# A state-space convolution and a low-rank feed-forward layer: generation reordered, mean and low-rank term as full-height matmuls, last output turned to token rows

### What is the reference?

```python
def _layernorm(x, axis=-1, eps=1e-5):
    m = jnp.mean(x, axis=axis, keepdims=True)
    v = jnp.var(x, axis=axis, keepdims=True)
    return (x - m) / jnp.sqrt(v + eps)
# attn: K = S4 kernel of length 4096 from (Lambda, p, q, Vc, Ct, Bp, step):
#   at_roots = c * (k00 - k01 / (1 + k11) * k10), Cauchy sums at 4096 roots of unity
#   y = causal convolution of u with K along the feature axis, + D[0] * u
# ffn: W_eff = U_top*relu(S_top*alpha+beta) @ Vh_top + U_tail*S_tail @ Vh_tail
#              + U_tail_r*S_tail_r*relu(D) @ R @ Vh_tail_r ; x @ W_eff.T + bias
x = L0_attn_u                       # (8, 2048, 4096)
x = _layernorm(x + attn(x))
x = _layernorm(x + ffn(x))
```

### Which lines change?

Generation: the constants come in two loads, the tangent table goes by another queue, and the loads of u wait for it. The two right-hand-side columns and the identity lie side by side in `cst`, so that one fp32 matmul of 136 columns gives sums and transpose together. The Cauchy blocks, squarings and rows are interleaved on TensorE; the final Cauchy sums have the 8 weights stationary and 272 columns moving. The mean is subtracted from the accumulation by a matmul with a matrix of -1 in two rows; MR holds the mean in row 0 and its bf16 rounding remainder in row 1. The low-rank term uses all 128 rows, with zeros where a group doesn't belong. The second pass's last stage turns each 128x128 block by a matmul with the identity, so that the mean and the scale are per-partition scalars, and both VectorE and ScalarE write banks out. That output is stored as token rows, 512 KB a store, and joined on the host by a copy.

```diff
+        def cauchy(j):
...
+            if j >= 4:
+                t.wait_ge(kAC, AC_K[f"RD{j - 4}"])
+            t.matmul(b[:, 0:136], rbuf[:, sl], cst[:, 8:144], start=True, stop=True)
+            t.matmul(b[:, 136:272], dbuf[:, sl], cst[:, 0:136], start=True, stop=True).then_inc(kPE, 1)
...
+        for j in (8, 9, 10, 11):
+            cauchy(j)
+        square(0)
+        square(1)
+        for j in (12, 13, 14, 15):
+            cauchy(j)
+        square(2)
+        square(3)
...
+        for j in range(16):
+            m = t.matmul(bank(6)[0:8, 0:272], C("wt")[:, 8 * j:8 * j + 8], RD[:, 272 * j:272 * j + 272],
+                         start=(j == 0), stop=(j == 15))
...
-                t.matmul(bank(4)[:, 8 * j:8 * j + 8], rbuf[:, sl], rhs12[:, 0:8], start=True, stop=False)
-                t.matmul(bank(4)[:, 8 * j:8 * j + 8], dbuf[:, sl], rhs12[:, 8:16], start=False, stop=True)
-                t.matmul(bank(2)[:, 128 * i:128 * i + 128], rbuf[:, sl], C("I"), start=True, stop=True)
-                m = t.matmul(bank(3)[:, 128 * i:128 * i + 128], dbuf[:, sl], C("I"), start=True, stop=True)
...
+            def less_mean(k):
+                for tb in range(2):
+                    m = t.matmul(bank(2 * (k % 3) + tb), NMb[:, :], MR[:, tb * 512:tb * 512 + 512],
+                                 start=False, stop=True, skip_group_check=True)
                 m.then_inc(pX, 1)
...
+            for k in range(2, NCH):
+                if k >= 3:
+                    t.wait_ge(dT, 32 * p + k - 2)
+                conv_out(k)
+                less_mean(k)
...
-                            t.matmul(o, Qst[32 * g:32 * g + 6, (oc % 8) * 128:(oc % 8) * 128 + 128],
-                                     TDR[32 * g:32 * g + 6, tb * 512:tb * 512 + 512], start=False,
+                            t.matmul(o, Qst[:, (oc % 8) * 128:(oc % 8) * 128 + 128],
+                                     TDg[g][:, tb * 512:tb * 512 + 512], start=False,
                                      stop=False, skip_group_check=True)
...
+        def turn(i):
+            q, f = divmod(i, 8)
+            for j in range(4):
+                m = t.matmul(bank(i % 6)[:, 128 * j:128 * j + 128],
+                             ch(A, 4 * f + j)[:, q * 128:q * 128 + 128], Ib[:, :], start=True, stop=True)
+            m.then_inc(pF, 1)
...
+            v.wait_ge(pM, 2 * p + 2)
+            v.tensor_copy(MR, ps[3][:, :]).then_inc(dM, 1)
+            v.wait_ge(dM, 2 * p + 1)
+            v.scalar_tensor_tensor(MR, MR, mu[:, 0:1], ps[3][:, :], OP.mult, OP.add
+                                   ).then_inc(dM, 1)
             for k in range(NCH):
-                t_ = tmp[:, (k % 2) * TOK:(k % 2 + 1) * TOK]
                 v.wait_ge(pX, 32 * p + k + 1)
-                v.scalar_tensor_tensor(t_, ch(u, k), D1[:, 0:1], ps[k % 3][:, :], OP.mult, OP.add
-                                       ).then_inc(dX, 1)
-                v.wait_ge(dX, 32 * p + k + 1)
-                v.tensor_tensor(ch(x, k), t_, mb[:, :], OP.subtract).then_inc(dT, 1)
+                v.scalar_tensor_tensor(ch(x, k), ch(u, k), D1[:, 0:1], ps[k % 3][:, :], OP.mult, OP.add
+                                       ).then_inc(dT, 1)
...
+            for g in range(4):
+                v.tensor_scalar(TDg[g], TDR[:, :], mu[:, 1 + g:2 + g], None, OP.mult).then_inc(dTg, 1)
...
-            v.tensor_tensor(tstg[k % 6], ch(A, k), accs[:, :], OP.subtract).then_inc(dS, 1)
-            v.wait_ge(dS, NCH + i + 1)
-            v.tensor_tensor(tstg[k % 6], tstg[k % 6], accq[:, :], OP.mult).then_inc(dO, 1)
+            v.tensor_scalar(fstg[q % 4][:, f * 512:f * 512 + 512], bank(i % 6), st[:, 32 + q:33 + q],
+                            st[:, 40 + q:41 + q], OP.mult, OP.add).then_inc(dF, 1)
...
+            s.activation(fstg[q % 4][:, f * 512:f * 512 + 512], bank(i % 6), AF.Identity,
+                         bias=st[:, 40 + q:41 + q], scale=st[:, 32 + q:33 + q]).then_inc(aF, 1)
```

More of the change, by code:

```diff
@@ L31 @@
 NCST = _at
+NC1 = CST["J"][0]
 def order(*names):
@@ L106, in build @@
     D1 = sb("D1", 128, 1, F32)
-    mu45 = sb("mu45", 128, 1, F32)
+    mu = sb("mu", 128, 6, F32)
+    NMb = sb("NMb", 128, 128, BF16)
+    Ib = sb("Ib", 128, 128, BF16)
+    st = sb("st", 128, 48, F32)
     at = [0]
@@ L116, in build @@
     cst = scratch(NCST)
[L117 removed]
+    tanb = tmp[:, :]
     dbuf = scratch(2048)
     rbuf = scratch(2048)
[L120 to L121 removed]
+    RD = scratch(16 * 272)
     Pst = [scratch(128) for _ in range(8)]
@@ L141, in build @@
     assert at[0] <= 16384
-    qhi = DT.bitcast(BF16)[:, 0:1024]
+    qhi = dbuf.bitcast(BF16)[:, 0:1024]
+    ee = scratch(272)
+    assert at[0] <= 16384
     uq = W[:, 0:8192].bitcast(F32)
@@ L155, in sem @@
         return es.enter_context(nc.semaphore(name))
-    sCst, sTan, sUq, sKz, sKr, sHk = [sem(n) for n in ("sCst", "sTan", "sUq", "sKz", "sKr", "sHk")]
-    kPE, kDV, kAC = sem("kPE"), sem("kDV"), sem("kAC")
+    sC1, sC2, sTan, sUq, sKz, sKr, sHk = [sem(n) for n in ("sC1", "sC2", "sTan", "sUq", "sKz", "sKr", "sHk")]
+    kPE, kDV, kAC, gZ = sem("kPE"), sem("kDV"), sem("kAC"), sem("gZ")
     sU = [sem(f"sU{i}") for i in range(16)]
@@ L160, in build @@
     pP = sem("pP")
[L161 to L166, removed]
+    pZ, pM, pX, pTd, pRep, pVar, pSt, pF = [sem(n) for n in (
+        "pZ", "pM", "pX", "pTd", "pRep", "pVar", "pSt", "pF")]
+    aZ, aTd, aV, aSg, aT1, aQ, aL, aF = [sem(n) for n in (
+        "aZ", "aTd", "aV", "aSg", "aT1", "aQ", "aL", "aF")]
+    dM, dT, dV, dSg, dTr, dTg, dIn, dY, dAs, dAq, dSt, dS, dO, dF = [sem(n) for n in (
+        "dM", "dT", "dV", "dSg", "dTr", "dTg", "dIn", "dY", "dAs", "dAq", "dSt", "dS", "dO", "dF")]
     sYs = [sem(f"sYs{i}") for i in range(4)]
@@ L169, in build @@
     sOs = [sem(f"sOs{i}") for i in range(3)]
-    sOt = [sem(f"sOt{i}") for i in range(6)]
+    sOt = [sem(f"sOt{i}") for i in range(4)]
     R_ = [A, B]
@@ L183, in build @@
     ostg = [Z[:, (2 + 2 * i) * TOK:(4 + 2 * i) * TOK].bitcast(F32) for i in range(3)]
-    tstg = [Z[:, 2 * i * TOK:2 * (i + 1) * TOK].bitcast(F32) for i in range(6)]
-    POOL_CH = [k for k in range(NCH) if k % 3 == 2]
-    VEC_CH = [k for k in range(NCH) if k % 3 != 2]
+    MR = TDR[:, :]
+    TD = Z[0:4, 13 * TOK:14 * TOK]
+    TDg = [Z[:, (8 + g) * TOK:(9 + g) * TOK] for g in range(4)]
+    fstg = [B[:, 8192 * i:8192 * (i + 1)].bitcast(F32) for i in range(4)]
     def gpsimd_program(g):
+        g.memset(Qst[:, :], 0.0).then_inc(gZ, 1)
+        g.wait_ge(sTan, 32)
         for k in range(NCH):
@@ L212, in gpsimd_program @@
                     u_next(k)
[L213 to L221, removed]
     def sync_program(s):
[L225 to L228, removed]
+        s.dma_start(out=cst[:, 0:NC1], in_=IN["cst"][:, 0:NC1]).then_inc(sC1, 16)
+        s.dma_start(out=cst[:, NC1:NCST], in_=IN["cst"][:, NC1:NCST]).then_inc(sC2, 16)
         s.dma_start(out=uq[0:5, :], in_=IN["uq"][:, :]).then_inc(sUq, 16)
@@ L249, in sync_program @@
             s.wait_ge(dO, k + 1)
-            s.dma_start(out=OUT[0, k, :, :], in_=ostg[k % 3]).then_inc(sOs[k % 3], 16)
+            s.dma_start(out=OUT0[k, :, :], in_=ostg[k % 3]).then_inc(sOs[k % 3], 16)
             if k + 2 < NCH:
                 s.dma_start(out=ystg[k % 2], in_=YD[k + 2, :, :]).then_inc(sYl[k % 2], 16)
[L253 to L258, removed]
@@ L259, in sync_program @@
         for i in range(3):
             s.wait_ge(sOs[i], 16 * len(range(i, NCH, 3)))
-        for i in range(6):
-            s.wait_ge(sOt[i], 16 * len(range(i, NCH, 6)))
-    def tensor_kernel_gen(t):
[L266 to L278, removed]
+        for q in range(8):
+            for e in range(4):
+                s.wait_ge(aF, 4 * q + e + 1)
+                s.wait_ge(dF, 4 * q + e + 1)
+                s.dma_start(out=OUT1[q * 128:q * 128 + 128, e * 1024:e * 1024 + 1024],
+                            in_=fstg[q % 4][:, e * 1024:e * 1024 + 1024]).then_inc(sOt[q % 4], 16)
@@ new lines, in sync_program, with square @@
+        for i in range(4):
+            s.wait_ge(sOt[i], 128)
+    def tensor_kernel_gen(t):
+        def cauchy(j):
+            b, sl = bank(2 + j % 4), slice(j * 128, j * 128 + 128)
+            if j % 4 == 0:
+                t.wait_ge(kDV, DV_K[f"DR{j // 4}"])
+            if j >= 4:
+                t.wait_ge(kAC, AC_K[f"RD{j - 4}"])
+            t.matmul(b[:, 0:136], rbuf[:, sl], cst[:, 8:144], start=True, stop=True)
+            t.matmul(b[:, 136:272], dbuf[:, sl], cst[:, 0:136], start=True, stop=True).then_inc(kPE, 1)
+        def square(s):
@@ L288, in tensor_kernel_gen, with more_rows @@
             t.matmul(b[:, 256:256 + k], PTst[s % 2], H[:, 0:k], start=True, stop=True).then_inc(kPE, 1)
+        def more_rows(i):
+            k = 1 << (i - 1)
+            t.wait_ge(kDV, DV_K[f"o{i - 1}"])
+            t.matmul(bank(2 + i % 2)[:, 0:k], Pst[i - 1], O[:, 0:k], start=True, stop=True
+                     ).then_inc(kPE, 1)
+        t.wait_ge(sC1, 16)
```

(215 more changed lines are left out.)

165 lines of the change are left out of this document (87 added, 78 removed), and 13 rows, old and new, of tables (DV_K, WIDTHS).

### What does the profiler show before the change?

How to read it: one execution, slowest core, us unless ns; L and a number is a source line. 1 busy time by engine, 2 the same in 40 slices (tenths; PEclk the granted TensorE clock), 3 DMA queues, 4 the chain that set the end, 5 groups by cost and what they waited for, 6 DMA issues and landing times.

```text
span 2324.9 us, 23536 instructions; the slowest of 8 cores (2320.8 to 2324.9 us)
## 1 busy us (share of the span) xinstructions
PE 2109.1 (91%) x9460; PEld 948.7 (41%) x9460; DVE 700.3 (30%) x849; ACT 293.0 (13%) x443; POOL 229.4 (10%) x344
## 2 busy tenths in 40 slices
PE   4795999999999999999995999999999999999920
PEld 4631444444444444444441344444444444444400
DVE  4129311100001222222229554410001222222279
ACT  2030122200110000000030122210100000000000
POOL 2000000000000111111000000000000000000055
PEclk9999999999999999999999999999999999999965
DMA  9020244444444555555430488854444444444224
GB/s 171 8 46 0 37 76 79 74 81 73 73 79 81 108 109 109 109 109 109 91 59 0 98 193 189 190 106 77 73 75 71 73 73 73 73 73 73 46 90 199
DMA packets 65081, 204.80 MB, mean 88 GB/s; under 512 B 7239, under 2 KB 7369, under 8 KB 64841
## 3 DMA queue, kind: packets, MB, share of 16 engines
q0 software_dynamic: 46080, 151.02, 39.5%
q1 hardware_dynamic: 18894, 52.29, 6.3%
HBM read 312.32 MB, written 41.94 MB: 152 GB/s over the span
## 4 chain that ended last, share of the span: by engine, by line
PE 87%; DVE 7%; issue 5%; ACT 1%; DMA 0%; DVEq 0%; ACTq 0%
PE ps L459 39%; PE ps L425 38%; DVE tmp L701 3%; DVE Z L764 2%; PE ps L454 2%; PE ps L412 1%; PE ps L351 1%; PE ps L356 1%; PE ps L357 1%; PE ps L352 1%; PE ps L365 1%; PE ps L363 0%; PE ps L306 0%; DVE Z L766 0%; DMA B<-cst 0%
## 5 line engine op out<-in xcount | busy, mean ns | idle before, releaser
L459 PE MATMUL ps<-A,W 128*128 128x512 bf16 x2048 | 453.3, 379 | 1.2 <-ACT A L841 1.2
L459 PE MATMUL ps<-B,W 128*128 128x512 bf16 x2048 | 453.3, 379 | 1.1 <-ACT B L841 1.1
L425 PE MATMUL ps<-B,W 128*128 128x512 bf16 x2048 | 442.5, 379 | 0.0
L425 PE MATMUL ps<-A,W 128*128 128x512 bf16 x2048 | 442.5, 379 | 0.0
L425 PEld LDWEIGHTS ps<-A,W 128*128 128x128 bf16 x2048 | 200.2, 98 | 242.4 <-issue 1.4
L425 PEld LDWEIGHTS ps<-B,W 128*128 128x128 bf16 x2048 | 200.2, 98 | 242.4 <-issue 1.4
L459 PEld LDWEIGHTS ps<-A,W 128*128 128x128 bf16 x2048 | 195.1, 98 | 242.5 <-issue 16.2
L459 PEld LDWEIGHTS ps<-B,W 128*128 128x128 bf16 x2048 | 195.0, 98 | 242.5 <-issue 16.1
L749 DVE TENSOR_TENSOR B<-ps,B 128x512 bf16<-128x512 f32 x64 | 44.3, 692 | 445.7 <-PE ps L459 445.7
L749 DVE TENSOR_TENSOR A<-ps,A 128x512 bf16<-128x512 f32 x64 | 44.3, 692 | 445.6 <-PE ps L459 445.6
L206 POOL DMA_DIRECT2D W<-V x128 | 67.6, 530 | 1119.5 <-PE ps L425 985.2
(11 more groups left out here) (275 smaller groups left out, 1191.3 us busy)
## 6 DMA issues: line engine op xcount, KB each, us to landing
W<-V POOLq DMA_DIRECT2D x128, 512.0 KB, 6.0
W<-U POOLq DMA_DIRECT2D x128, 512.0 KB, 6.0
OUT<-Z SPq DMA_DIRECT2D x64, 512.0 KB, 3.6
A<-u POOLq DMA_DIRECT2D x32, 256.0 KB, 28.7
YD<-B SPq DMA_DIRECT2D x32, 256.0 KB, 6.8
B<-u POOLq DMA_DIRECT2D x32, 256.0 KB, 7.0
Z<-YD SPq DMA_DIRECT2D x32, 256.0 KB, 8.0
B<-tan SPq DMA_DIRECT2D x2, 512.0 KB, 11.6
```

The costliest lines, as they stand in the source:

```text
L425: m = t.matmul(bank(2 * (rc % 3) + tb), W[:, w0:w0 + 128], cht(x, 16 * h + i, tb), start=(h == 0 and i == 0), stop=(h == 1 and i == 15), s ...
L459: m = t.matmul(o, W[:, w0:w0 + 128], cht(u, 16 * h + i, tb), start=(h == 0 and i == 0), stop=(h == 1 and i == 15), skip_group_check=True)
```

### How fast was the old version?

| | us |
|---|---|
| time, median of 3 runs | 2383.33 (2354.33 to 2509.5) |
| the profiled execution's own time | 2326.39 |
| span of the profiled execution | 2324.9 |
| TensorE matmul busy | 2109.1 (91%) |
| VectorE busy | 700.3 (30%) |
| ScalarE busy | 293.0 (13%) |
| chain that ended last: TensorE | 87% |
| chain that ended last: VectorE | 7% |

### What was expected?

The prediction took TensorE, busy 91% of the span, to bound the kernel. Four savings summing to 155 us took the profiled 2326 to 2170 us; higher timed runs made it 2205 us, range 2150 to 2270.

### Did it help?

The kernel now needs 4.4% less time.

| | before | after |
|---|---|---|
| time, us, median | 2368.83 of 4 runs (2326.41 to 2509.5) | 2235.88 of 4 runs (2235.26 to 2236.79) |
| ratio | | 0.9555, 95% interval 0.942 to 0.969 |
| profiled execution, time / span, us | 2326.39 / 2324.9 | 2235.48 / 2233.6 |
| TensorE matmul busy, us | 2109.1 | 2147.6 |
| VectorE busy, us | 700.3 | 560.6 |

The change is faster by 4.5%.

A forecast was written before the change was run, and what follows sets the result against it.

The forecast's parts named there:

- The sum: Whole kernel: the four savings together give 155 us, taking the profiled execution from 2326 to 2170 us.
- Convolution's output: Writing the convolution's output: TensorE replaces VectorE's second operation and sets the pace, saving 30 us a pass, 60 in all.
- Generation: Kernel generation at the start, a serial chain until 113.94 us: four matmuls a block become two; 25 us saved.
- Full-height low-rank matmul: Second big product: six-row matmuls cost 0.42 us each, full-height ones 0.216; 128 of them give back 26 us.
- Tail: Final evictions and stores: evictions split over two engines, so stores lead, some 50 us against about 95; 45 us saved.
- The step from 2170 to 2205 us: Whole kernel: forecast set at 2205 us, above the profiled 2170, because timed runs of before lie higher, at 2383.
- The strongest way to no gain: Half-clock convolution stages of 96 us, stores at 185 GB/s, no six-row or generation gain: about 2385 us; within 2%: 0.04.

### Why the prediction held, and where its terms were off

**The main cause.** The time fell because VectorE and the serial start no longer hold TensorE and the stores up: on an undisturbed core 51 us were won in the convolution's output (each chunk now takes one VectorE operation and not two, and TensorE subtracts the mean), 37 in the tail, 35 in the generation, and 27 by the full-height low-rank matmul, 150 in all (2324.9 to 2174.3 us). Undisturbed means that the core ran the two big products at full clock. The measured time fell less, to 2235.88, because pairs of cores ran the start of the V product, the first of the two big ones, at a granted clock of 0.81 for some 160 us and lost 28.4 us in the first pass and 28.7 in the second.

**The sum** took 155 us off the profiled execution and gave 2170 us for it (the four terms as stated add up to 156). The profiled execution took 2235.48 us, so as it was put the sum missed; for the undisturbed cores of that execution, at 2165.7 to 2175.3 us, it holds. That it comes within 5 us of the 150 measured there is partly luck, since two terms were too large by 9 and 8 us and one too small by 10. Its four terms:

- Convolution's output, forecast 60 us, measured 51. The mechanism was right: TensorE sets the pace, at 49.4 us a pass where 50 were reckoned, with VectorE's idle time ended by the new matmul. The size of before was wrong. The two VectorE operations were added up to 80 us, but the stage held TensorE for 75.0 us only, since the last chunks overlap the low-rank projection behind it. With the mean put back on VectorE alone, the stage took 75.3 us again and the cores ended about 51 us later; moving only the mean to TensorE in the kernel before brought 51 us (2326.66 to 2275.18).
- Generation, forecast 25 us, measured 35. The forecast had four matmuls of a Cauchy block, 1.7 us, become two of about 1 us, and no gain from 16 wider final sums; it left out that the granted clock could change. On core 0, eight of the 16 blocks ran at the pace of a granted clock of 0.50 (1.2 GHz) and took 0.90 us each, as forecast; the other eight ran at 1.00 (2.4 GHz) and took 0.46. The wider sums took 9.2 us where 32 narrow ones had taken 13.8, but not by being wider: at the pace of 0.50 they would take some 14.4 us (an estimate: 16 times the 0.90 us of two 136-column matmuls), so the assumption holds at equal pace. The clock rose to 1.00 while TensorE worked through the reordered blocks, and again within the sums. Blocks and sums together account for some 9 us of the ten that were not forecast (an estimate from the same figures, if all of it lay on the path). No run took this part alone; its size is read from the two traces.
- Full-height low-rank matmul, forecast 26 us (0.42 us for a six-row matmul, 0.216 for a full one), measured 27. With six rows put back alone the cores ended at 2200.1 to 2203.5 us, against 2165.7 to 2175.3 for undisturbed ones with full height, and the U product, the second big one, took 469.3 us a pass against 456.0. The Trainium skill's page TensorEngine Tiling (Array Packing), section Tiling Modes, says that a change of tiling mode drains TensorE; the trace agrees, if six rows count as another mode, in so far as a six-row matmul starts 0.11 us later than a full one would and the next one 0.31 us after it and not 0.22, with no other engine waited for.
- Tail, forecast 45 us (95 to 50), measured 37 (96.4 to 59.1 from the first eviction). The stores lead, as forecast. The rate was the faulty step: 185 GB/s at a share of 0.46 was extended to 400 GB/s at full share, and the DMA was full at 288 to 304 GB/s, so that 16.8 MB at some 300 GB/s take 56 us and not 42. The rows stored are pieces of 4 KB of rows of 16 KB now, where they were whole rows of 4 KB; whether that is the reason was not tried. More cores writing at the same time didn't make it slower: with the mean put back on VectorE all eight cores were in this stage together, and core 0 took 56.4 us, against 59.1 in the changed kernel, where only four were. No run took the tail's change alone.

**The step from 2170 to 2205 us** was reasoned from timed runs of before lying higher than its profiled one. No such difference came after: the profiled execution, at 2235.48 us, was as long as the other three (2235.26 to 2236.79), and in each of the four at least one pair of cores ended at 2230 to 2235 us. The 35 us stood for a loss with no mechanism behind it, and the loss came to about 60. Two of the higher runs of before, at 2354.33 and 2383.33 us, lie 28 and 57 us above the profiled one, as one and two of these losses would; the spans of their single cores aren't known, so that isn't shown. That 2235.88 lies inside the range is owed to its slack, and that part is luck.

**The strongest way to no gain** was put down to a half clock in the thin stages. That didn't happen: the convolution stage ran at 1.00. (The half clock did show in part of the generation, where the pace of before had been that of half clock throughout.) The loss came where the forecast saw none, in the V product, whose code is the same.

**What brings the 0.81.** Call the convolution's output thin where VectorE sets its pace (75 us) and dense where TensorE does (49 us). First it is a matter of the chip or the hour: on one chip kernels of both kinds ran without a stretch, among them the changed kernel with six-row matmuls, whose convolution stage is that of the change; that chip was tried at one time only, so the two aren't told apart. Then, on a chip that has it, the stage ahead: with kernels side by side, those with a thin convolution stage had 7 stretches in 11 runs and those with a dense one 26 in 9. So the mean by matmul wins 51 us and seems to return part of it: side by side there, the changed kernel took 2236.07 us and the same with the mean back on VectorE 2258.45, 22 us apart, but the intervals of their ratios overlap, so the size of what remains isn't shown. Whether it is the density itself, the granted clock in the stage (0.93 on average before, 1.00 after), the shorter time to the V product, or how closely the cores arrive together, these runs don't tell. A rest of 10 us ahead of the V product was tried only where no stretch came.

### What carries over to other kernels?

Read the span of every core, not only the slowest: here the sum of the parts came out on the early cores, and on the late ones two fifths of it (59 of 150 us) were given back. When work is moved to TensorE, reckon its stage by what it then does per chunk, and take the gain from the stage's length in the timeline, not from the added durations of the engine that held it. A store rate at half a share is no rate at a full one. When an instruction comes out faster than reckoned, look at the granted clock of the stretch before crediting its new shape.

### What did the runs show of the hardware that had not been expected?

In these traces the granted clock has a third level besides 1.2 and 2.4 GHz: 0.81 of full speed, for some 160 us each time (on core 2 after, from 203 to 363 and from 1240 to 1401 us), while TensorE is full before, during and after; then it returns to 1.00 with the same product going on. The Trainium skill's page TensorE: Matmul & The Clock Gate, section Part 1: The HAM clock gate, tells of a peak-current limit at 13/16 that takes a whole die once three of its cores run dense matmuls and holds while the load lasts. The level agrees (0.81). The rest doesn't: in the profiled execution one pair of neighbouring cores of each die had it (2 and 3, 4 and 5) and the other didn't (0 and 1, 6 and 7), all eight ran the same product, and it ended under load. The measurement decides. In the profiled executions it came at the start of the V product alone, never in the equally full U product.
